# Way down and gate as one product with their weights' two parts side by side; the queries' bias in the last input's row

### What does this kernel compute?

```python
def ffn(x):                        # run twice, on layernorm(x), its half added to x
    h = gamma1 * x * rsqrt(mean(x * x) + 1e-6)
    q = h @ Wq + bq                # D = 256
    kv = (h @ Wdown + bdown) @ Wup + bup   # 256 -> 64 -> 512
    att = softmax(q k^T / sqrt(16))        # per token, its 16 heads over its 16 heads
    x = x + (att @ v) @ Wo + bo
    h2 = gamma2 * x * rsqrt(mean(x * x) + 1e-6)
    gate = softmax(h2 @ Wg + bg)           # 8 experts
    return x + sum_e gate[e] * (h2 @ We[e])

x = x + 0.5 * ffn(layernorm(x))
x = x + attention(layernorm(x))    # per batch of 512 tokens, 8 groups of 32
x = x + 0.5 * ffn(layernorm(x))
```

### What does the change do?

- `wd` and `wg` hold the rounded weights and their rest side by side as output columns. One product of hT's (h2's) hi and one of its lo per half of the inputs, four in all in place of six, give both sums: way down in partitions 0 to 63 and 64 to 127, the gate in 0 to 7 and 8 to 15. VectorE adds the two halves: two steps in `la_lo`, a reduction ahead of the maximum in `gate_sub`.
- Token inputs sum to zero, so the last one is minus the sum of the others. Its weight row (times gamma1) is subtracted from every other row, and the freed last row holds the bias, against a constant 1 in `xs`. Gamma1 moves from the split of hT into the weights (`fold`), so hT is split in one instruction for a pair of tiles where it took two. The queries' opening product with the bias goes, and so does `bdn`.
- At the start the loads are other and more (rows of weights, the last row broadcast), with fills of `last`, `gam` and `bgate`.
- The durations in `all_steps` and the weights of the scheduler are others, so the order of all the work and the PSUM banks may be too.

```diff
-SOONER = {"gateT": 17000, "la_one": 16900, "oT": 9800, "add": 7500, "q_up": 6000, "xs": 4200, "turn_probs": 1100,
-          "gate_sub": 500, "q": 300, "wo": -200, "out_turn": -700, "stats": -1500, "q_zero": -1700, "kv_turn": -8000,
-          "x1_base": -12000, "ysum": -13300, "mult": -31800}
-FIRST = {0: 10000, 1: 10000, 7: 15000}
+SOONER = {"turn_out": 35900, "rms2": 30500, "q_zero": 28900, "oT": 22400, "oT_lo": 19700, "attend": 14400, "h2_hi": 12800,
+          "oT_hi": 11800, "hT_hi": 10000, "expand_A": 8800, "kv": 8100, "expand_P": 8000, "h2_lo": 7900, "xs": 5300,
+          "xs2": 5100, "wo": 3800, "hT": 3000, "hT_lo": 2500, "la_one": 2000, "gateT": 1800, "turn_probs": 400, "q": 400,
+          "gate": -500, "add": -1500, "down": -1900, "out_turn": -2000, "x1_base": -4000, "q_up": -7600, "stats": -14100,
+          "rest_lo": -28100}
+FIRST = {0: 2000, 1: 2000, 2: 15000, 6: 5000, 7: 5000}
...
-                    terms = [(wd[:, y_, kk, :], hT[:, x_, kk, cols]) for kk in range(KC) for x_, y_ in THREE]
+                    terms = [(wd[:, kk, :, :].rearrange("p w l -> p (w l)"), hT[:, x_, kk, cols]) for kk in range(KC) for x_ in range(2)]
...
-                    open_with_bias(e, b)
                     for i in (2 * p, 2 * p + 1):
-                        ins = product(e, psum[:, b, (i % 2) * D:(i % 2 + 1) * D], three(hT, i, wq), True)
+                        ins = product(e, psum[:, b, (i % 2) * D:(i % 2 + 1) * D], three(hT, i, wq))
...
-                    terms = [(wg[:, y_, kk, :], h2[k % 2][:, x_, kk, cols]) for kk in range(KC) for x_, y_ in THREE]
-                    product(e, psum[0:E, b, cols], terms).then_inc(s_gl, 1)
+                    terms = [(wg[:, kk, :, :].rearrange("p w e -> p (w e)"), h2[k % 2][:, x_, kk, cols]) for kk in range(KC) for x_ in range(2)]
+                    product(e, psum[0:2 * E, b, cols], terms).then_inc(s_gl, 1)
...
+                elif name == "fold":
+
+                    w, cols, load = ((raw_d, slice(0, L), l_wd), (raw_q, slice(L, L + D), l_wq))[k]
+                    e.wait_ge(load, 48)
+                    e.wait_ge(l_gam1, 32)
+                    e.wait_ge(s_last, 1)
+                    for kk in range(KC):
+                        ins = e.scalar_tensor_tensor(out=w[:, kk, :], in0=w[:, kk, :], scalar=gam[:, 0, kk:kk + 1],
+                                                     in1=last[:, kk, cols], op0=ALU.mult, op1=ALU.subtract)
+                    ins.then_inc(s_fold, 1)
...
-                    for kk in range(KC):
-                        ins = e.scalar_tensor_tensor(out=hT[:, 1, kk, cols], in0=pair_bank(b)[:, kk, :], scalar=gam[:, 0, kk:kk + 1],
-                                                     in1=hT[:, 0, kk, cols].bitcast(F32), op0=ALU.mult, op1=ALU.subtract)
-                    ins.then_inc(s_hT_lo, 1)
+                    e.tensor_tensor(hT[:, 1, :, cols], pair_bank(b), hT[:, 0, :, cols].bitcast(F32), ALU.subtract).then_inc(s_hT_lo, 1)
                 elif name == "la_lo":
-                    up = slice(L, 2 * L)
+
+                    low, up = slice(0, L), slice(L, 2 * L)
                     cols = span(tiles_in(k, piece[2]), P)
                     e.wait_ge(s_la_hi, done(k, piece[2]))
-                    e.scalar_tensor_tensor(out=la[up, cols], in0=psum[up, b, cols], scalar=bdn[up, 0:1],
-                                           in1=la[up, cols].bitcast(F32), op0=ALU.add, op1=ALU.subtract).then_inc(s_la_lo, 1)
+                    own.step(e.tensor_tensor(la[up, cols], psum[low, b, cols], la[low, cols].bitcast(F32), ALU.subtract))
+                    e.wait_ge(own.sem, own.n)
+                    e.tensor_tensor(la[up, cols], psum[up, b, cols], la[up, cols].bitcast(F32), ALU.add).then_inc(s_la_lo, 1)
...
-                    pg = psum[:, b, span(tiles, E)].rearrange("p (i e) -> p i e", e=E)
+                    both = psum[:, b, span(tiles, 2 * E)].rearrange("p (i w e) -> p i e w", w=2, e=E)
+                    pg = gl[:, own_t, :]
...
+                    own.step(e.tensor_reduce(pg, both, AX.X, ALU.add))
...
-                    for kk in range(KC):
-                        ins = e.activation(hT[:, 0, kk, cols], pair_bank(b)[:, kk, :], ACT.Copy, scale=gam[:, 0, kk:kk + 1])
-                    ins.then_inc(s_hT_hi, 1)
+                    e.activation(hT[:, 0, :, cols], pair_bank(b), ACT.Copy).then_inc(s_hT_hi, 1)
...
-                    e.activation(la[:, cols], psum[:, b, cols], ACT.Identity, bias=bdn[:, 0:1]).then_inc(s_la_hi, 1)
+                    e.activation(la[0:L, cols], psum[0:L, b, cols], ACT.Copy).then_inc(s_la_hi, 1)
...
                     for i in (2 * p, 2 * p + 1):
-                        ins = e.tensor_scalar(xs[:, i, :], X[:, s, i, :], r[:, 1, i:i + 1], nm[:, 1, i:i + 1],
+                        ins = e.tensor_scalar(xs[:, i, 0:D - 1], X[:, s, i, 0:D - 1], r[:, 1, i:i + 1], nm[:, 1, i:i + 1],
                                               ALU.mult, ALU.add)
...
+            with_bias(raw_d, "L0_ffn_Wdown", "L0_ffn_bdown", l_wd)
+            gamma1 = a["L0_ffn_gamma1"].rearrange("(c o) -> c o", o=1)
+            e.wait_ge(s_blank, 1)
+            e.dma_start(gam[:, 0, 0:1], gamma1[0:P]).then_inc(l_gam1, 16)
+            e.dma_start(gam[0:P - 1, 0, 1:2], gamma1[P:D - 1]).then_inc(l_gam1, 16)
+            e.dma_start(g_last[:, :], gamma1[D - 1:D].to_broadcast([P, 1])).then_inc(l_last, 16)
+            e.wait_ge(s_blank, 2)
+            for cols, weights in ((slice(0, L), "L0_ffn_Wdown"), (slice(L, L + D), "L0_ffn_Wq")):
+                for k in range(KC):
+                    e.dma_start(last[0:P - k, k, cols], a[weights][D - 1:D].to_broadcast([P - k, a[weights].shape[1]])).then_inc(l_last, 16)
+            with_bias(raw_q, "L0_ffn_Wq", "L0_ffn_bq", l_wq)
```

More of the change, by code:

```diff
@@ L98, in all_steps @@
         put("SP", 4000 + 1000 * s, ("tokens", s), ("we_lo", 1, 3) if s < 6 else ("rest_lo", 10))
-    for n, (landed, hi, lo) in enumerate(((5000, 450, 450), (7100, 650, 720), (9200, 1300, 1300), (10500, 650, 720),
+    for n, (landed, hi, lo) in enumerate(((5500, 300, 300), (8500, 650, 720), (10200, 650, 0), (11500, 650, 720),
                                           (13000, 650, 1300), (13500, 250, 250), (28500, 1900, 1100), (30500, 1900, 1100),
@@ L103, in all_steps @@
         put("SP", landed, ("load", n), ("we_lo", 1, 3) if n >= 8 else None)
-        put("ACT", hi, ("split_hi", n), ("load", n))
+        if n < 2:
+            put("DVE", (260, 640)[n], ("fold", n), ("load", n), ("last", 0))
+        put("ACT", hi, ("split_hi", n), ("fold", n) if n < 2 else ("load", n))
         if n in (0, 1, 3):
             put("DVE", lo, ("split_lo", n), ("split_hi", n))
-        elif n not in (6, 7):
+        elif n not in (2, 6, 7):
             put("POOL", lo, ("rest_lo", n), ("split_hi", n))
+    put("SP", 7500, ("rows", 0))
+    put("ACT", 640, ("last", 0), ("rows", 0))
     for n in range(4):
@@ L122, in all_steps @@
             put("PE", 435, ("hT", s, p), ("xs", s, p), ("down", s - 1, before), ("q", s - 1, p))
-            put("ACT", 735, ("hT_hi", s, p), ("hT", s, p))
-            put("DVE", 785, ("hT_lo", s, p), ("hT_hi", s, p))
+            put("ACT", 490, ("hT_hi", s, p), ("hT", s, p))
+            put("DVE", 610, ("hT_lo", s, p), ("hT_hi", s, p))
         for w in range(split):
             own = (w,) if split == 2 else (0, 1)
-            put("PE", size(1400, 720), ("down", s, w), *(("hT_lo", s, p) for p in own), ("kv", s - 1, own[-1]), ("split_lo", 0))
+            put("PE", size(940, 490), ("down", s, w), *(("hT_lo", s, p) for p in own), ("kv", s - 1, own[-1]), ("split_lo", 0))
             put("ACT", size(580, 370), ("la_hi", s, w), ("down", s, w))
             put("POOL", size(570, 360), ("la_one", s, w), ("la_hi", s, w), ("kv", s - 1, own[-1]))
-            put("DVE", size(675, 410), ("la_lo", s, w), ("la_hi", s, w))
+            put("DVE", size(1330, 800), ("la_lo", s, w), ("la_hi", s, w))
         for p in range(NT // 2):
             c = 2 * s + p
-            put("PE", 1640, ("q", s, p), ("hT_lo", s, p), ("scores", c - 2), ("split_lo", 1), ("rest_lo", 2))
+            put("PE", 1405, ("q", s, p), ("hT_lo", s, p), ("scores", c - 2), ("split_lo", 1))
             put("DVE", 1030, ("q_turn", s, p), ("q", s, p))
@@ L173, in all_steps @@
             turned = ("gateT", s - 1, before) if w == 0 else ("gateT", s, 0)
-            put("PE", size(1400, 720), ("gate", s, w), *(("h2_lo", s, p) for p in own), turned, ("rest_lo", 5))
+            put("PE", size(950, 490), ("gate", s, w), *(("h2_lo", s, p) for p in own), turned, ("rest_lo", 5))
             put("ACT", size(570, 350), ("gate_copy", s, w), ("gate", s, w))
             put("PE", size(300, 200), ("gateT", s, w), ("gate_copy", s, w), last)
-            put("DVE", size(335, 290), ("gate_sub", s, w), ("gateT", s, w))
+            put("DVE", size(560, 520), ("gate_sub", s, w), ("gateT", s, w))
             put("ACT", 120, ("gate_exp", s, w), ("gate_sub", s, w))
```

(59 more changed lines are left out.)

72 lines of the change are left out of this document (27 added, 45 removed).

### What does the profiler show before the change?

The page is one execution under the profiler, slowest core; times in us unless marked ns, Lnnn a source line. Parts: engine busy times, 40 slices in busy tenths (PEclk is TensorE's granted clock), DMA queues, the critical chain, the costliest instruction groups (busy, mean ns, idle before and its releaser), DMA issues. The chain is left out here.

```text
span 1063.0 us, 28430 instructions
## 1 busy us (share of the span) xinstructions
PE 1007.6 (95%) x11320; PEld 785.9 (74%) x11320; DVE 817.3 (77%) x1260; ACT 672.7 (63%) x1379; POOL 789.4 (74%) x807
## 2 busy tenths in 40 slices
PE   4899999999999989999999999888999999999997
PEld 4687888888887866766766766556888888887875
DVE  6777777777865379999999999977868677777642
ACT  4875556466754457777777776658656565666632
POOL 7979678596744459889889889995876685775544
PEclk9999999999999999999999999989999999999999
DMA  6020100000000000000000000000000000000000
GB/s 203 3 70 5 38 2 2 1 3 1 2 2 1 2 1 2 2 2 2 2 2 1 2 1 2 2 1 3 2 22 2 21 6 17 22 2 22 2 20 40
DMA packets 8409, 14.28 MB, mean 13 GB/s; under 512 B 2516, under 2 KB 6102, under 8 KB 8280
## 3 DMA queue, kind: packets, MB, share of 16 engines
q1 hardware_dynamic: 8280, 12.47, 3.5%
HBM read 8.28 MB, written 4.19 MB: 12 GB/s over the span
## 5 line engine op out<-in xcount | busy, mean ns | idle before, releaser
L469 PE MATMUL psum<-we,h 128*128 128x512 f32 x1536 | 393.1, 401 | 0.0
L469 PEld LDWEIGHTS psum<-we,h 128*128 128x128 f32 x1536 | 279.1, 188 | 62.0 <-issue 0.5
L1086 DVE SCALAR_TENSOR_TENSOR X<-psum,gate,X 128x256 f32<-128x256 f32 x256 | 123.2, 481 | 78.8 <-PE psum L469 64.4
L1257 ACT ACTIVATE late<-psum,gate 128x256 f32<-128x256 f32 x256 | 106.7, 470 | 112.8 <-PE psum L469 50.9
L1307 ACT ACTIVATE kvx<-psum 128x1024 f32<-128x1024 f32 x128 | 131.2, 1026 | 65.9 <-PE psum L847 65.7
L1112 DVE TENSOR_REDUCE oT<-psum 128x128 fp32r<-128x1024 f32 x128 | 154.7, 1219 | 16.6 <-PE psum L837 16.3
L1440 POOL TENSOR_TENSOR late<-late 128x512 f32<-128x512 f32 x64 | 82.4, 1288 | 90.6 <-ACT late L1257 90.6
L1118 DVE TENSOR_REDUCE late<-kvx 128x256 f32<-128x2048 f32 x64 | 145.7, 2276 | 0.1
L1482 POOL TENSOR_TENSOR kvx<-kvx,late 128x2048 f32<-128x2048 f32 x32 | 125.7, 3929 | 21.3 <-ACT late L1314 21.3
L1482 POOL TENSOR_TENSOR late<-kvx,late 128x2048 f32<-128x2048 f32 x32 | 125.2, 3912 | 16.4 <-ACT late L1314 16.4
L847 PE MATMUL psum<-oT,neg_id 128*128 128x512 f32 x256 | 90.0, 433 | 14.1 <-DVE oT L1112 13.7
(11 more groups left out here) (152 smaller groups left out, 1980.0 us busy)
## 6 DMA issues: line engine op xcount, KB each, us to landing
X<-in_L_attn_hidden_states SPq DMA_DIRECT2D x8, 512.0 KB, 5.6
out<-X SPq DMA_DIRECT2D x8, 512.0 KB, 2.6
X<-in_L_ffn_We SPq DMA_DIRECT2D x2, 1024.0 KB, 11.4
kvx<-in_L_ffn_Wq SPq DMA_DIRECT2D x1, 256.0 KB, 2.8
kvx<-in_L_ffn_Wup SPq DMA_DIRECT2D x2, 128.0 KB, 2.5
kvx<-in_L_ffn_Wo SPq DMA_DIRECT2D x1, 256.0 KB, 4.1
X<-in_L_attn_Wk SPq DMA_DIRECT2D x1, 256.0 KB, 2.6
X<-in_L_attn_Wq SPq DMA_DIRECT2D x1, 256.0 KB, 2.9
```

What stands on the lines that cost most here:

```text
L469: ins = e.matmul(out_ap, l, r, start=(n == 0 and not opened), stop=(n == len(terms) - 1), skip_group_check=opened)
L1086: e.scalar_tensor_tensor(out=xi, in0=psum[:, u % 3, w * D:(w + 1) * D], scalar=gate[k % 2][:, i, 2 * n + w:2 * n + w + 1], in1=xi, op0=ALU ...
L1257: e.activation(y[:, n // 2 * 2 + w, :], psum[:, u % 3, w * D:(w + 1) * D], ACT.Copy, scale=gate[k % 2][:, i, 2 * n + w:2 * n + w + 1]).the ...
```

### How long did it take before?

| | before |
|---|---|
| timed, median of 2 | 1065.66 us (1064.13 to 1067.18) |
| the profiled execution | 1064.95 us, span 1063.0 us |
| TensorE busy | 1007.6 us, 95% |
| TensorE weight load busy | 785.9 us, 74% |
| VectorE busy | 817.3 us, 77% |
| GpSimd busy | 789.4 us, 74% |
| ScalarE busy | 672.7 us, 63% |
| mean granted TensorE clock | 0.989 |

### Faster or slower?

The edit cost 0.72% of the run time.

The changed kernel took 1072.92 us (median of 9 runs, 1071.49 to 1074.05), the kernel before 1065.0 us (median of 8). The ratio is 1.0072, 95% interval 1.006 to 1.0084: 0.7% slower, where 1044 us was forecast. The profiled execution's span is 1069.6 us against 1063.0.

The account below looks back on a forecast made before the run. TensorE was taken to set the pace in both feed-forward passes (busy 316.50 of 320 us); 22.4 us less work, 1 to 2 us more for the start and nothing for the new order gave 1044 us, range 1036 to 1052 us.

Parts of the forecast that it names:

- the one on the start: Start of the kernel: more loads and a fold ahead of each weight's split, nearly hidden, costing 1 to 2 us.
- What leaves TensorE leaves the time: Feed-forward passes: way down 7.5 us, gate 7.5 and queries' opening product 7.4 leave the time almost in full, 22.4 us less.
- The new order of work: Order of all work: counted as nothing, though it may give or take some 4 us where the passes meet attention.
- VectorE's longer chain: Way down's rest and gate: added VectorE steps, perhaps 0.9 us in each of 16 jobs, mostly beside the path.
- The way to slower that was named: Jobs and seams: order and doubled la_lo leave TensorE waiting 1.5 us in each of 16 jobs, about 1068 us; no separate chance.

### Why was the prediction wrong?

**The main cause: the start's loads cost 18.8 us.** 1044 us was forecast, some 21 us less than before; the changed kernel took 1072.92 us, 7.9 us more. With the start's loads as before, and every step on a compute engine and its order kept but for two of GpSimd's fills, it took 1054.09 us. The first way down starts at 30.89 us in the changed kernel, at 13.8 us with the plain loads, at 14.59 us before; from the first expert on, the changed kernel with and without them agree within 0.2 us a stretch.

**Most of that is the loads of 127 rows.** The last row's place goes to the bias, so a weight's second half is loaded as 127 rows and one. Cutting each load of 127 rows into 112 and 15 gave back 11.8 us (1061.16 us), with five loads more to issue. Loading the queries' weights as 128, 127 and 1 rows in the kernel before cost 5.4 us (1069.52 against 1064.11 us) and moved its first way down by 5.5 us. While such a load runs, 0.07 of the 16 DMA engines are busy and 24 GB/s move. That is about one engine. The Trainium skill, page "DMA: Bandwidth & Descriptors", section "Why a DMA increments its semaphore by 16 and not by 1", says how many engines a load is spread over: the largest number up to 16 that divides the slowest dimension of both sides, which is 16 for 128 partitions and 1 for 127. Worked out from that rule, 112 rows take 16 engines and 15 rows take 15, and the trace agrees as far as it shows: 0.07 of the engines under 127 rows, and the holds gone with 112 and 15.

**The other 7.1 us of the start** (1061.16 to 1054.09) are what is left of the new loads: with the 127 rows cut, the last row's scaling starts at 14.17 us, and hT's split stands behind the weights' splits in ScalarE's order. How much of it is the number of loads and how much the broadcasts' own landing was not separated.

**The step that failed** is the one on the start. The forecast had the larger start nearly hidden, at 1 to 2 us. It put broadcasts, scaling, fold and split at 11 to 13 us; they ended at 28.4 us. It had the second batch's tokens issued some 2 us later; they were issued at 21.61 us where it was 6.92. No row of the kernel before showed a load of 127 rows, and the estimate priced all loads like the even ones there. It also looked at the weights alone. hT needs no weight, but its split follows theirs in ScalarE's order, so a late weight held both. It read the 0.99 us ahead of the first way down as the distance from hT's last input; the row gives it as TensorE's idle time until hT's split.

**What leaves TensorE leaves the time:** right in kind, too large. The forecast counted 22.4 us. The same products put back as mere work raised TensorE's busy time by 20.8 us and cost 16.2 us (1077.33 against 1061.16 us), 7.0 up to the attention, 9.3 from there on and none before the first expert, where TensorE idles for other engines in any case. The forecast took its price from a stretch where TensorE is busy 316.50 of 320 us and multiplied it by all jobs.

**The new order of work:** the forecast put no price on it, with some 4 us either way where the passes meet attention. Its range was larger, and it was not felt there alone. The old scheduler weights made the kernel with the cut loads 11.7 us slower (1072.88 us). The merged products alone in the kernel before, at old weights, gave nothing (1064.61 us): 9.9 us gained from the first expert on and 9.8 lost between the first way down and it. In the changed kernel that stretch is 45.8 us where it was 42.1, and 44.3 with plain loads. One wait in it is new: TensorE stands 3.17 us for VectorE's split of the up weights, and 2.79 us with plain loads; in the kernel before that split was done at 10.4 us, ahead of the first way down. No run moves it alone, so its price, and what else lengthens the stretch, stay open.

**VectorE's longer chain:** the forecast had it beside the path, and in the changed kernel it is as far as the traces show. VectorE's busy time is 817.3 us in both kernels, and TensorE waited 0.8 us in all for the second step of la's rest ahead of the keys and values. The way to slower that was named, TensorE waiting 1.5 us in each job for it, was not how the time came out slower. Whether the added steps push back other work of VectorE's between the first way down and the first expert was not tested.

**The sum as measured:** by stretches of the two traces it closes. The first way down starts 16.3 us later, the stretch from there to the first expert is 3.7 us longer (45.8 against 42.1), the one up to the attention 5.4 us shorter (302.1 against 307.5) and the rest 8.0 us shorter (690.8 against 698.8). That makes the 6.6 us between the spans (1069.6 and 1063.0). By the runs, 16.2 us less for the products and 18.8 us more for the start's loads make 2.6 us more, and the changed kernel is 7.9 us slower. Most of the 5.3 us between lie where the new steps and order meet the same loads or products: 2.2 us ahead of the first expert with plain loads (44.3 against 42.1), and 1.7 and 0.7 us behind it with the products put back (309.2 against 307.5, 699.5 against 698.8). No run isolates them.

### What carries over to other kernels?

Before a saving in a saturated stretch is summed up, look at what the change asks of the first microseconds, where nothing overlaps: 16.3 us of delay to the first way down outweighed all the products saved. Keep a load of 127 partitions off the start; where a row must be left out, cut the load, as here into 112 and 15 rows. A step that waits for a late load also holds those behind it in its engine's order that don't need the load: hT's split started at 28.86 us, its input ready at 12.75.

### What did the runs show of the hardware?

- Under loads of 127 rows of 1 KB, 24 GB/s moved with 0.07 of the DMA engines busy, while from 22 to 26 us, with other loads in the queue, 245 to 302 GB/s moved. What is issued behind such a load can be held: 5.37 us in the changed kernel, where several such loads stood in line, and 1.17 us behind a single one.
- TensorE's clock fell behind the wait for `wu`, and not by the late start as such. In the changed kernel TensorE stood from 38 to 40 us and on to 40.22 us, and from 44 to 52 us the granted clock was 0.50 and 0.53, the level of 1.2 GHz. With plain loads, its first way down at 13.8 us, TensorE stood from 20 to 22 us for the same split, and from 24 to 28 us the clock was 0.50 too. In the kernel before with Wq loaded as 128, 127 and 1 rows, whose first way down started as late as 20.11 us, the clock from there to the first expert was 1.00. The kernel before had a shorter fall, to 0.62 and 0.53 from 26 to 30 us, after TensorE had been busy 0.61 of the 2 us ahead. The changed kernel, then the one with plain loads:

```profile
44.00:48.00 4.00, 3.45 (x20) 2.26 (x22) 2.09 (x3) 2.80 (x6) 3.79 (x7) 0.50 0.00 0
48.00:52.00 4.00, 4.00 (x76) 3.83 (x68) 2.69 (x4) 4.00 (x5) 3.36 (x6) 0.53 0.02 6
```

```profile
24.00:28.00 4.00, 2.82 (x9) 1.98 (x8) 2.46 (x3) 2.15 (x4) 3.85 (x6) 0.50 0.00 0
```

In the changed kernel a queries' group of 12 products took 2.64 us in that stretch; at the full level of 2.4 GHz, at 54.62 us, it took 1.67 us:

```profile
49.62 2.64 PE L477 MATMUL psum<-wq,hT 128*128 128x256 f32 x12
...
54.62 1.67 PE L477 MATMUL psum<-wq,hT 128*128 128x256 f32 x12
```
